# ScalarE's order within a slot of the attention loop: exponential ahead of the half swaps and the two planes

**Profile.** One profiled execution on the slowest core, in us unless ns is written; L12 is line 12 of the kernel. 1 busy time (PEld: TensorE's weight loads), 2 busy tenths in 40 slices (PEclk: granted clock), 3 DMA queues, 4 the chain that ended last, 5 costly groups with the idle time before them and its releaser, 6 DMA issues. The chain is left out here.

```text
span 1845.8 us, 26974 instructions
## 1 busy us (share of the span) xinstructions
PE 1559.8 (85%) x9634; PEld 1057.1 (57%) x9634; DVE 983.0 (53%) x1777; ACT 710.5 (38%) x1018; POOL 883.7 (48%) x1340
## 2 busy tenths in 40 slices
PE   5789999999977289999999996467999999998754
PEld 4445555555543168878788785343555555565444
DVE  6656567576563399311311313365666766757316
ACT  3346546556543155211211211133653654644200
POOL 5246446446322488568686877331541632521132
PEclk9899999999998599999999998678999999999877
DMA  5454645645642890220401301533333353453175
GB/s 199 119 125 137 154 111 153 182 116 155 173 116 76 286 317 12 92 80 7 148 6 57 97 12 51 208 110 94 87 100 112 112 145 91 127 133 111 45 279 182
DMA packets 166471, 226.80 MB, mean 123 GB/s; under 512 B 17744, under 2 KB 127696, under 8 KB 161872
## 3 DMA queue, kind: packets, MB, share of 16 engines
q1 hardware_dynamic: 154480, 188.81, 35.7%
q0 software_dynamic: 6304, 31.46, 4.9%
q10 hardware_dynamic: 5568, 4.98, 0.8%
HBM read 155.17 MB, written 69.25 MB: 122 GB/s over the span
## 5 line engine op out<-in xcount | busy, mean ns | idle before, releaser
L600 ACT ACTIVATE a_pt<-a_ps 128x1280 f32<-128x1280 f32 x256 | 316.5, 1236 | 244.6 <-PE a_ps L983 242.5
L721 DVE TENSOR_REDUCE a_fm<-a_ps 128x1 f32<-128x512 f32 (+1 forms) x512 | 278.1, 550 | 136.3 <-PE a_ps L940 136.3
L934 PE MATMUL a_ps<-a_ks,a_qs 96*128 96x512 bf16 (+3 forms) x1024 | 255.9, 307 | 32.0 <-DVE a_fm L721 18.2
L977 PE MATMUL a_ps<-a_qs,a_ks 99*128 99x512 bf16 (+3 forms) x1024 | 233.1, 306 | 28.2 <-ACT a_pt L600 19.2
L721 DVE TENSOR_REDUCE a_bm<-a_ps 128x4 f32<-128x512 f32 x256 | 176.2, 688 | 123.3 <-PE a_ps L940 121.5
L977 PEld LDWEIGHTS a_ps<-a_qs,a_ks 99*128 99x128 bf16 x1024 | 91.4, 99 | 204.3 <-issue 88.9
L74 PE MATMUL f_ps<-f_x_hi,f_w_hi 128*128 128x512 f32 x448 | 178.0, 397 | 31.3 <-DVE f_w_lo L1308 21.7
L1005 PE MATMUL a_pv<-a_pt,a_vaug 128*17 128x512 f32 (+3 forms) x2048 | 181.1, 449 | 15.0 <-ACT a_pt L600 13.5
L1211 POOL TENSOR_SCALAR f_code<-f_idx 128x128 f32<-128x128 int32 x240 | 181.2, 755 | 17.4
L75 PE MATMUL f_ps<-f_x_lo,f_w_hi 128*128 128x512 f32 x448 | 176.3, 394 | 0.0
L76 PE MATMUL f_ps<-f_x_hi,f_w_lo 128*128 128x512 f32 x448 | 176.1, 393 | 0.0
(11 more groups left out here) (191 smaller groups left out, 3256.4 us busy)
## 6 DMA issues: line engine op xcount, KB each, us to landing
a_qs<-q_planes SPq DMA_DIRECT2D x64, 192.0 KB
a_ks<-k_planes SPq DMA_DIRECT2D x64, 192.0 KB
a_wpiece<-in_w SPq DMA_DIRECT2D x84, 128.0 KB, 2.6
a_wpiece<-in_mean_w SPq DMA_DIRECT2D x84, 128.0 KB, 4.8
f_w_diff<-in_w SPq DMA_DIRECT2D x21, 512.0 KB, 9.2
f_w_base<-in_mean_w SPq DMA_DIRECT2D x21, 512.0 KB, 9.2
q_planes<-a_pl SPq DMA_DIRECT2D x24, 384.0 KB, 2.6
k_planes<-a_pl SPq DMA_DIRECT2D x24, 384.0 KB, 4.8
```

Of the source, the lines that this page charges most:

```text
L600: act.activation(pt[:, G % PTR, :], ps[1][:, 0:SC], ACT.Exp, scale=float(D) ** -0.5).then_inc(exp_done, 1)
L721: dve.tensor_reduce(out, ps[0][:, c0:c0 + n * k].rearrange("p (a k) -> p a k", k=k), AX.X, ALU.max).then_inc(s_read, 1)
L934: return pe.matmul(ps[0][:, S_AT[i]:S_AT[i] + P * (i + 1)], qs[0:ROWS, q % RING, c0 + i * P:c0 + (i + 1) * P], ks[0:ROWS, q % RING, c0:c0 ...
L977: return pe.matmul(ps[1][:, ST_AT[j]:ST_AT[j] + T - P * j], ks[0:rows, q % RING, c0 + j * P:c0 + (j + 1) * P], qs[0:rows, q % RING, c0 + P ...
```

**Old kernel.**

| | before |
|---|---|
| median of 3 runs | 1851.5 us |
| the profiled execution | 1847.46 us, its span 1845.8 us |
| mean granted TensorE clock | 0.932 |
| TensorE (PE) matmuls busy | 1559.8 us, 85% of the span |
| VectorE (DVE) busy | 983.0 us, 53% |
| ScalarE (ACT) busy | 710.5 us, 38% |
| GpSimd (POOL) busy | 883.7 us, 48% |
| stretch 200 to 400 us: PE, DVE, ACT, POOL busy | 190.87, 129.22, 110.53, 93.39 us of 200 |
| stretch 1300 to 1450 us: PE, DVE, ACT, POOL busy | 144.79, 98.98, 78.54, 61.97 us of 150 |

**Task.**

```python
def attention(x, wq, wk, wv, wo):
    q, k, v = (x @ w.T for w in (wq, wk, wv))         # to (B, 32 heads, T, 16)
    q, k = rope(q), rope(k)                           # x * cos + rotate_half(x) * sin
    scores = einsum('bnth,bnsh->bnts', q, k) * 16 ** -0.5
    scores = where(causal, scores, -inf)
    attn = softmax(scores, axis=-1)
    return (attn @ v) @ wo.T

x = layernorm(x + attention(x, ...))
x = layernorm(x + ffn(x, ...))                        # twice: layer 0, layer 1
```

**Change tried.** In the slot loop of ScalarE, `send_max` and `exp` move ahead of `swap` and of `plane_high`; `plane_high` and `plane_middle` then stand back to back. `send_max` comes only in odd slots and `swap` only in even ones, so those two never meet in one slot: in even slots `exp` and `swap` change places, in odd slots `exp` and `plane_high` do. Nothing is added or left out.

```diff
@@ -637,17 +637,16 @@
                 i = tr_at(s - 1)
                 if i is not None:
                     copy_tile(i)
+                if s % 4 == 1 and 5 <= s <= NH + 1:
+                    send_max((s - 5) // 4)
+                if 0 <= s - LAG < NH:
+                    exp(s - LAG)
                 n = qk_at(s - 2)
                 if n is not None:
                     swap(n)
-                if s % 4 == 1 and 5 <= s <= NH + 1:
-                    send_max((s - 5) // 4)
                 n = qk_at(s - 3)
                 if n is not None:
                     plane_high(n)
-                if 0 <= s - LAG < NH:
-                    exp(s - LAG)
-                if n is not None:
                     plane_middle(n)
                 j = at_split(s)
                 if j is not None:
```

**Outcome.** Run time went up by 8.0%.

The changed kernel took 1999.1 us (median of 4 runs, 1994.45 to 2005.41) against 1851.9 us for the kernel before: 1.080 times as long, 95% interval 1.077 to 1.083, or 147 us more.

A forecast was written before the change was run, and what follows sets the result against it. TensorE was taken to set the pace of the slot loops. New waits of 96 us, less 16 of old swap waits and 15 taken back, gave 65 us, about 4 of which may vanish: 1912 us, range 1889 to 1934 us.

The forecast's parts named there:

- a sum of 65: Whole kernel: 96 us of new waits less 16 of old swap waits and 15 taken back; about 4 may vanish.
- The waits that the new order makes in even slots: Projection stage, even slots: TensorE waits 2.0 us instead of 0.55 for both half swaps, 48 times, 96 us.
- the two planes: Odd slots: ScalarE waits for GpSimd between them, which can delay the next exponential a little, within the range.
- the gain it counted: Some 15 of 19.2 us of the transposed scores' waits for the exponential, partly from the high plane ahead, taken back.
- the pace is TensorE's: Slot loops: TensorE, busy 190.87 of 200 and 144.79 of 150 us, sets the pace; longer waits there lengthen the kernel.
- the 96 that were forecast: Even slots with a swap: 8 per following batch, 3 batches, 2 layers, 48 waits of 2.0 us, 96 us.
- The 4 us that were to vanish in other idle time: TensorE: about 4 us of the 65 us sum may vanish in its other idle time.

**Why the prediction was wrong.**

The sign was right and the size was not: 61 us were forecast (a sum of 65, of which 4 might vanish) and 147 us measured, and 1999 us lies far above the range of 1889 to 1934 us. The waits that the new order makes in even slots were sized rightly. Two terms failed: the sum took TensorE's work between the waits as unchanged, and it put next to nothing on the two planes; a third, the gain it counted, was too large.

**The cause, as measured.** TensorE's wait for the swap, ScalarE's two copies that empty the bank of the projections, rose from 16.3 to 120.5 us (104.2 more), and its unchanged products took 46.6 us longer, as the granted clock fell in and behind the long waits; its wait for the exponential fell by 3.2 us. That makes 147.6 us, against 148.6 us by which the profiled span grew. The same sum, without the exponential's wait, nearly closes for each part alone (the spans are of the profiled executions, 1910.9, 1950.5 and 1995.9 us):

| kernel | wait for the swap, more than before | TensorE busy, more than before | sum | span, more than before |
|---|---|---|---|---|
| odd slots' order alone (median 1910.1 us) | 41.7 | 19.5 | 61.2 | 63.6 |
| even slots' order alone (median 1959.4 us) | 82.5 | 19.2 | 101.7 | 103.2 |
| both, the change (median 1999.1 us) | 104.2 | 46.6 | 150.8 | 148.6 |

**Where the change acts, and the wait per slot.** The prediction said that the pace is TensorE's, that in each of 48 even slots it can't go on until both half swaps are done, and that with the exponential (1.24 us) ahead of the copies (1.23 us a pair) it would wait 2.0 us. This held: with the even slots' order changed alone, 45 of 48 waits were 1.83 to 2.06 us and three 2.23 to 2.24, 98.8 us in all, against the 96 that were forecast.

The Trainium skill, "PSUM — Partial Sum Buffer", section "Engine vs sequencer instructions", says that ScalarE's queue is strict first in, first out. The trace of the kernel with only the even slots changed agrees: the product with the cosines that the copies wait for was over at 178.84 us, and yet ScalarE stood idle for 0.21 us until the exponential's scores were ready, began the exponential at 179.66 us and the copies only behind it, at 180.92 us.

**The planes back to back: a term put down as small.** In odd slots the change puts ScalarE's two steps `plane_high` and `plane_middle`, between which GpSimd has a subtraction of 1.16 us, next to each other behind the exponential. The prediction said that this "can delay the next exponential a little". The odd slots' order added 21.7 us of waits on top of the even slots' order (120.5 against 98.8). With the odd slots' order alone, the swap still ahead of the exponential, the kernel took 1910.1 us, 58 us over before. Before, the subtraction ran under ScalarE's exponential. After, ScalarE stands idle between the planes for 61.0 us in 48 places (3.7 us before) until GpSimd is done. Whatever comes behind the middle plane, the exponential or the swap, comes later for it; in layer 0 the piece of the weight sums (0.6 us) stands in that list too, and waits reached 3.88 us.

**What was to be won back.** 15 us of TensorE's waits for the exponential were counted as a gain. They fell by 3.2 us. The prediction had taken them to come from the high plane ahead of the exponential. In the trace of the kernel before, that was so in 8 of the 28 waits, 3.7 us in all, and with the odd slots' order alone these 8 are gone and 16.6 us are left. In 18 of the other 20 the exponential itself had started as soon as its scores were there, so no order on ScalarE could bring it forward. The 4 us that were to vanish in other idle time can't be seen: TensorE's idle time rose by 102.0 us, these two waits by 101.0.

**The clock: a term that was missing.** The sum counted waits and took the work between them as constant. In the changed kernel the granted clock fell from 2.4 to 1.2 GHz while TensorE stood still, in a wait of 3.15 us for instance, and the half projection behind that wait ran at half clock: 0.63 us a product instead of 0.40. In the 2 us behind TensorE's wait for the swap the clock was under 0.9 (of full) in 22 of 48 places, before the change in none of 27. That it is the standing still that costs, and not the wait as such, the added products show: with 18 products without use at the start of each wait the changed kernel fell from 1999.1 to 1963.6 us, its mean clock rose from 0.911 to 0.932, that of before, and its own products were busy for 1569.7 us instead of 1606.4 (1559.8 before). In the kernel with the even slots' order alone the same products took the time from 1959.4 to 1934.6 us and the busy time of the others from 1579.0 to 1558.7 us.

By the mean clock, the time at half clock is 2 x (1 - 0.911) x 1994.4 = 355 us after and 2 x (1 - 0.932) x 1845.8 = 251 us before, 104 us more. The Trainium skill, "TensorE: Matmul & The Clock Gate", section "Terms", puts the penalty at about the throttled time times (1 - K/N), where K of every N clock pulses pass, which is half of it at 1.2 GHz: 52 us as an estimate. The trace's own number is 46.6 us, a little less; part of the half-clock time is spent waiting, as the last 0.84 us of that 3.15 us wait were.

So the missing 86 us are mainly the clock, 46.6 us; then waits for the swap beyond the forecast, 24.5 us (120.5 against 96), of which 21.7 came with the odd slots' order; then the gain that didn't come, 11.8 us, and the 4 us that didn't vanish.

What stays open: how the loss of the odd slots' order divides between the later start of the high plane and the idle time between the planes was not tried on the chip. The waits speak for the idle time: with the odd slots' order alone ScalarE idled 57.2 us more between the planes (60.9 against 3.7) and 17.9 us less ahead of the swaps (8.6 against 26.5), 39.3 us net, near the 41.7 us by which TensorE's waits for the swap grew.

**What to carry to other kernels.**

In an engine's fixed list, put first what another engine is waiting for at that moment, here the copies that empty the one bank of the projections, and not what is merely long; and leave independent work between two steps that have another engine's step between them. When TensorE's waits grow, price the work behind them too: look at the granted clock after the waits. Here the longest of these waits went from 1.5 to 3.9 us, and the slower products cost 46.6 us on top of 104.2 us of added waiting.

**What the runs showed of the hardware that wasn't expected.**

Waits of nearly one length ended differently: with the even slots' order alone, 45 waits of 1.83 to 2.06 us and three of 2.23 to 2.24 us, the clock in the 2 us behind the wait was under 0.9 in 14 of 48 places and 1.0 in the others. Why these 14 is not shown. So what one standstill costs can't be read off its length, while the sum over many could be measured, and most of it undone by products without use.
